# Perceiver layer with a selective-scan block: opening fused into cross-attention, and one of four channel pairs convolved on the matrix engine

### What is the reference?

```python
x = x + xattn(layernorm(x), ctx)      # 16 batches x 128 queries, 2048 keys, 16 heads, width 512
x = x + mamba_block(layernorm(x))     # below; then its own MLP
x = x + expert_ffn(layernorm(x))

xz = Z @ in_proj_w.T;  x, z = split(xz)                    # inner width 1024 = 4 pairs of 2 x 128 channels
x  = silu(causal_depthwise_conv(x, conv_w) + conv_b)       # 4 taps
dt, B, C = split(x @ x_proj_w.T)
dt = softplus(dt @ dt_proj_w.T + dt_proj_b)                # relu(t) + log(1 + exp(-|t|))
h_t = exp(dt * A) * h_(t-1) + dt * B * x;  y = h . C + x * D
out = (y * silu(z)) @ out_proj_w.T
```

### Which lines change?

The query projection moves into the attention block. Its operands use memory that attention needs later (`v_sb`, `k_hi`, `k_lo`, `probs`); x is double-buffered, four PSUM banks take the transposes, the next four batches are turned between the second and third product of a step, and POOL adds the output bias `bo` to x there and stores it. The attention weights and the first context block are loaded and split meanwhile. In the state-space block `bo` is no longer added; the two head products of the front go to two banks. The rounding of 1 + e goes from DVE to POOL in the steps, and in the front rounding, its error, the first dt and first dt*u go from POOL to DVE. Of the four channel pairs the last is copied by ACT to `u` and convolved on PE by diagonal matrices of its four taps, in four accumulating products per 128 channels, and SiLU with the bias reads PSUM. Three z half-projections move by a unit or three.

```diff
-    project_queries(nc, i["x"], i["xattn_wq"], i["xattn_bq"], q_dram)
-def cross_attention(nc, ctx_t, wk_t, wv_t, bk, bv, q_dram, attn_dram, heads):
+def cross_attention(nc, x, wq_t, bq, ctx_t, wk_t, wv_t, bk, bv, bo, q_dram, attn_dram, x_dram, heads):
@@ sync
+            load_x(0)
+            sp.dma_start(wq, ...).then_inc(wq_loaded, 16)
+            load_x(1)
+            sp.dma_start(bo_rows, bo.partition_broadcast(P)).then_inc(bo_loaded, 16)
...
+            load(0, 0)
+            for i in range(q_steps):
+                sp.wait_ge(bo_added, i + 1)
+                sp.dma_start(x_out_v[i], x_sb[i % 2]).then_inc(x_stored, 16)
+                if i + 2 < q_steps:
+                    sp.wait_ge(x_stored, (i + 1) * 16)
+                    load_x(i + 2)
+                store_queries(i)
@@ vector
+            normalise(0)
+            dve.wait_ge(wq_loaded, 16)
+            dve.tensor_copy(wq_hi, wq).then_inc(wq_high, 1)
+            low_queries(0)
+            dve.wait_ge(wq_high, 1)
+            dve.tensor_tensor(wq_lo, wq, wq_hi.bitcast(F32), ALU.subtract).then_inc(wq_low, 1)
+            normalise(1)
+            low_queries(1)
+            split_weights(0, wk_loaded, wk_hi, wk_lo)
+            normalise(2)
+            low_queries(2)
+            split_weights(1, wv_loaded, wv_hi, wv_lo)
+            normalise(3)
             high_part(0, 0)
+            low_queries(3)
@@ tensor
+            turn_queries(0)
+            for i in range(q_steps):
+                project_queries(i, 0)
+                project_queries(i, 1)
+                if i + 1 < q_steps:
+                    turn_queries(i + 1)
+                project_queries(i, 2)
+                project_queries(i, 3)
@@ mamba: units, and gpsimd
-    PE_IN_Z, PE_OUT = (14, 15, 16, 17, 20, 22, 24, 25), (27, 29, 31)
+    PE_IN_Z, PE_OUT = (14, 16, 17, 18, 20, 22, 24, 25), (27, 29, 31)
-    DVE_SUM, DVE_X1, DVE_CONV, DVE_M = 4, (3, 5), (12, 13, 14, 16), (25, 27)
+    DVE_SUM, DVE_X1, DVE_CONV = 4, (3, 5), (12, 13, 14)
+    PE_CONV = 15
+    taken = pairs - 1
             def rounding_error(j, h):
+                pool.wait_ge(exp_ready, j * 2 + h + 1)
+                pool.tensor_tensor(pool_wait_taker[:], zeros[:, 0:1], zeros[:, 0:1], ALU.add)
+                pool.tensor_scalar(e_round[h], e_neg[h], 1.0, -1.0, ALU.add, ALU.add).then_inc(rounded, 1)
                 pool.wait_ge(rounded, j * 2 + h + 1)
                 pool.tensor_tensor(e_neg[h], e_neg[h], e_round[h], ALU.subtract).then_inc(low_ready, 1)
-                    if not last and m == POOL_BO:
-                        add_bo(j)
@@ scalar
+            def copy_last(j, par):
+                act.wait_ge(x_product, (j + 1) * pairs)
+                act.copy(u[:, par, 2 * taken:, :],
+                         work[:, x_bank(taken), :].rearrange("p (c t) -> p c t", t=T)).then_inc(x_copied, 1)
             def silu_u(j, par):
-                act.wait_ge(x_taken, (j + 1) * pairs)
                 for h in range(2):
-                    hc = slice(h * half, (h + 1) * half)
-                    ins = act.activation(u[:, par, hc, :], u[:, par, hc, :], ACT.Silu)
+                    act.wait_ge(x_taken, j * taken + (2, taken)[h])
+                    hc = slice(h * half, min((h + 1) * half, 2 * taken))
+                    act.activation(u[:, par, hc, :], u[:, par, hc, :], ACT.Silu)
+                act.wait_ge(convolved, j + 1)
+                for cc in range(2):
+                    c = 2 * taken + cc
+                    ins = act.activation(u[:, par, c, :], work[:, x_bank(taken), cc * T:(cc + 1) * T], ACT.Silu,
+                                         bias=conv_b_sb[:, c:c + 1])
                 ins.then_inc(u_ready, 1)
@@ vector
-            def round_sum(j, h):
+            def rounding_error(j, h):
                 dve.wait_ge(exp_ready, j * 2 + h + 1)
                 dve.tensor_scalar(e_round[h], e_neg[h], 1.0, -1.0, ALU.add, ALU.add).then_inc(rounded, 1)
+                dve.wait_ge(rounded, j * 2 + h + 1)
+                dve.tensor_tensor(e_neg[h], e_neg[h], e_round[h], ALU.subtract).then_inc(low_ready, 1)
...
-                    if m in DVE_M:
-                        round_sum(j, DVE_M.index(m))
@@ tensor
+            def convolve_last(j, par):
+                pe.wait_ge(x_copied, j + 1)
+                for cc in range(2):
+                    out = by_batch(work[:, x_bank(taken), cc * T:(cc + 1) * T])
+                    x_in = by_batch(u[:, par, 2 * taken + cc, :])
+                    for shift in range(taps):
+                        ins = pe.matmul(out[:, :, shift:], tap_diag[:, cc, taps - 1 - shift], x_in[:, :, 0:seq - shift],
+                                        start=(shift == 0), stop=(shift == taps - 1), skip_group_check=True)
+                ins.then_inc(convolved, 1)
...
+                        if m == PE_CONV:
+                            convolve_last(j, 1 - par)
```

More of the change, by code:

```diff
@@ L39, in leave @@
         self.base, self.n = 0, before + per_iteration * iterations
[L42 to L201, removed]
-                pe.wait_ge(xn_lo_ready, (i + 1) * group + 2)
-                pe.wait_ge(weights_split, 2)
-                for g in range(chunks):
-                    if g >= 2:
-                        pe.wait_ge(q_ready, i * chunks + g - 1)
-                    cols = slice(g * P, (g + 1) * P)
-                    for n, (w, a) in enumerate(((wq_hi, xn_hi), (wq_lo, xn_hi), (wq_hi, xn_lo))):
-                        for k in range(chunks):
-                            ins = pe.matmul(q_ps[:, g % 2, :], w[:, k, cols], a[:, k, :],
-                                            start=(n == 0 and k == 0), stop=(n == 2 and k == chunks - 1))
-                    ins.then_inc(product_ready, 1)
-            run_steps(pe, body)
@@ L238, in cross_attention @@
     PROJ, MAX = 1, 3
+    group = 4
+    q_steps = batches // group
+    T = group * queries
+    assert q_steps == 4 and x.shape == (batches, queries, width)
     with ExitStack() as ctx:
@@ L264, in cross_attention @@
         ones_f = sb("ones_f", [P, hd])
-        bk_sb, bv_sb = sb("bk_sb", [P, chunks]), sb("bv_sb", [P, chunks])
+        bk_sb, bv_sb, bq_sb = sb("bk_sb", [P, chunks]), sb("bv_sb", [P, chunks]), sb("bq_sb", [P, chunks])
+        eps, minus_half = sb("q_eps", [P, group]), sb("q_minus_half", [P, group])
+        wait_taker = sb("q_wait_taker", [P, 1])
+        stats, moments = sb("q_stats", [P, group, 6]), sb("q_moments", [P, group, 2])
+        rstd = sb("q_rstd", [P, group])
+        wq = v_sb[:, 2 * chunks:3 * chunks, :]
+        q_out = v_sb[:, 3 * chunks:4 * chunks, :].rearrange("p b (g t) -> p b g t", t=queries)
+        wq_hi, wq_lo = (k_lo[:, n, :].rearrange("p (k o) -> p k o", o=width) for n in range(2))
+        xn_hi = [k_hi[:, par, :].rearrange("p (k t) -> p k t", t=T) for par in range(2)]
+        xn_lo = [k_hi[:, 2 + par, :].rearrange("p (k t) -> p k t", t=T) for par in range(2)]
+        x_sb = [probs[:, 2 * par:2 * par + 2].rearrange("p n j d -> p (n j) d") for par in range(2)]
+        xn = prob_sums[:]
+        bo_rows = out_sb[:].rearrange("p g t -> p (g t)")
         scores = ctx.enter_context(nc.psum_tensor("scores", [P, BANKS, QW], F32))
         misc = scores[:, 0, :]
+        turned_ps, q_ps = scores[:, 0:group, :], scores[:, group:group + 2, :]
         proj = scores[:, PROJ:PROJ + 2, :]
@@ L288, in cross_attention @@
         attn_ready, attn_stored = sem("attn_ready"), sem("attn_stored")
+        wq_loaded, x_loaded = sem("q_weights_loaded"), [sem("q_x_even_loaded"), sem("q_x_odd_loaded")]
+        wq_high, wq_low = sem("q_weights_high"), sem("q_weights_low")
+        stats_ready, moments_ready, rstd_ready = sem("q_stats_ready"), sem("q_moments_ready"), sem("q_rstd_ready")
+        xn_ready, turned = sem("q_xn_ready"), sem("q_turned")
+        xn_hi_ready, xn_lo_ready = sem("q_xn_hi_ready"), sem("q_xn_lo_ready")
+        product_ready, q_ready = sem("q_product_ready"), sem("q_ready")
+        q_stored = sem("q_stored")
+        bo_loaded, bo_added, x_stored = sem("q_bo_loaded"), sem("q_bo_added"), sem("q_x_stored")
         block = ctx.enter_context(nc.Block())
         ctx_v = ctx_t.rearrange("b (k p) s -> b p k s", p=P)
+        x_v, x_out_v = (t.rearrange("(s b) t d -> s t b d", b=group) for t in (x, x_dram))
+        q_v = q_dram.rearrange("(s b) p g t -> s p b g t", b=group)
         def block_cols(s):
@@ L311, in load, with load_x, store_queries @@
                 sp.dma_start(c_raw[:], ctx_v[b, :, :, block_cols(s)]).then_inc(ctx_loaded, 16)
-            load(0, 0)
+            def load_x(i):
+                sp.dma_start(x_sb[i % 2], x_v[i]).then_inc(x_loaded[i % 2], 16)
+            def store_queries(i):
+                sp.wait_ge(q_ready, (i + 1) * chunks)
+                sp.dma_start(q_v[i], q_out).then_inc(q_stored, 16)
+            load_x(0)
+            sp.dma_start(wq, wq_t.rearrange("(k p) o -> p k o", p=P)).then_inc(wq_loaded, 16)
+            load_x(1)
```

(178 more changed lines are left out.)

25 lines of the change are left out of this document (9 added, 16 removed).

### What does the profiler show before the change?

One profiled execution on the slowest core, in us unless ns is written; L12 is line 12 of the kernel. 1 busy time (PEld: TensorE's weight loads), 2 busy tenths in 40 slices (PEclk: granted clock), 3 DMA queues, 4 the chain that ended last, 5 costly groups with the idle time before them and its releaser, 6 DMA issues. The chain is left out here.

```text
span 4181.1 us, 85247 instructions
## 1 busy us (share of the span) xinstructions
PE 3875.4 (93%) x34816; PEld 2803.6 (67%) x34816; DVE 2889.5 (69%) x3028; ACT 1712.3 (41%) x3437; POOL 1166.0 (28%) x546
## 2 busy tenths in 40 slices
PE   6899999999999999999999978888888888599998
PEld 4677777777777777777777755454445543288776
DVE  3576676667667666766776656999999999764433
ACT  2144234324423432442343235666666666322221
POOL 0110110111011011101111106766786678420000
PEclk8999999999999999999999988999999999899999
DMA  2110101011010101001010021110211011120000
GB/s 106 61 37 25 44 27 37 32 36 36 27 44 27 37 32 36 31 31 44 27 35 34 24 100 56 52 56 14 61 56 56 19 52 46 58 86 25 30 20 16
DMA packets 92165, 175.02 MB, mean 42 GB/s; under 512 B 7825, under 2 KB 12305, under 8 KB 91826
## 3 DMA queue, kind: packets, MB, share of 16 engines
q1 hardware_dynamic: 91826, 169.88, 12.5%
HBM read 148.63 MB, written 21.23 MB: 41 GB/s over the span
## 5 line engine op out<-in xcount | busy, mean ns | idle before, releaser
L353 POOL TENSOR_TENSOR c_lo<-c_raw,c_hi 128x2048 fp32r<-128x2048 f32 x64 | 294.6, 4604 | 1991.0 <-DVE c_hi L413 1991.0
L963 POOL TENSOR_TENSOR b_drive<-b_dt_u,b_bc 128x1024 f32<-128x1024 f32 x256 | 601.4, 2358 | 256.6 <-PE b_y L1371 256.3
L464 DVE TENSOR_TENSOR prob_sums<-prob_sums,probs 128x1024 f32<-128x1024 f32 x480 | 566.7, 1222 | 113.7 <-ACT probs L385 113.7
L1371 PE MATMUL b_y<-b_drive,b_ident 128*128 128x512 f32 x1024 | 504.8, 620 | 146.0 <-DVE b_drive L1236 145.8
L437 DVE TENSOR_REDUCE max_parts<-scores 128x2 f32<-128x1024 f32 x512 | 602.1, 1219 | 40.5 <-PE scores L561 40.5
L385 ACT ACTIVATE probs<-scores 128x512 f32<-128x512 f32 x1024 | 529.1, 604 | 213.6 <-PE scores L592 213.6
L1225 DVE TENSOR_TENSOR_SCAN b_decay<-b_decay,b_drive 128x1024 f32<-128x1024 f32 x256 | 585.8, 2288 | 29.8 <-POOL b_drive L963 21.5
L429 DVE SCALAR_TENSOR_TENSOR k_lo<-scores,bk_sb,k_hi 128x512 fp32r<-128x512 f32 x256 | 192.3, 751 | 552.8 <-ACT k_hi L370 552.8
L1371 PEld LDWEIGHTS b_y<-b_drive,b_ident 128*128 128x128 f32 x1024 | 187.2, 193 | 388.3 <-DVE b_drive L1236 232.0
L370 ACT ACTIVATE k_hi<-scores,bk_sb 128x512 fp32r<-128x512 f32 x256 | 176.3, 689 | 627.9 <-PE scores L513 627.9
L1103 ACT ACTIVATE b_decay<-b_dt,b_a 128x254 f32<-128x254 f32 x1024 | 425.0, 461 | 0.4
(11 more groups left out here) (217 smaller groups left out, 6306.8 us busy)
## 6 DMA issues: line engine op xcount, KB each, us to landing
c_raw<-in_ctx SPq DMA_DIRECT2D x64, 1024.0 KB, 5.0
b_bc<-bc_scratch SPq DMA_DIRECT2D x128, 256.0 KB, 4.3
q_x<-in_x SPq DMA_DIRECT2D x4, 1024.0 KB, 6.4
q_scratch<-q_out SPq DMA_DIRECT2D x4, 1024.0 KB, 4.6
q_raw<-q_scratch SPq DMA_DIRECT2D x16, 256.0 KB, 2.6
attn_scratch<-attn_out_sb SPq DMA_DIRECT2D x16, 256.0 KB, 2.0
b_attn<-attn_scratch SPq DMA_DIRECT2D x8, 512.0 KB, 6.2
b_x<-in_x SPq DMA_DIRECT2D x8, 512.0 KB, 7.3
```

The source lines that it names most:

```text
L353: pool.tensor_tensor(c_lo[:, slot], c_raw[:], c_hi[:, slot].bitcast(F32), ALU.subtract).then_inc(c_lo_ready, 1)
L464: dve.tensor_tensor(part, part, probs[:, u % 4], ALU.add).then_inc(summed, 1)
L963: pool.tensor_tensor(drive[:, m % 4], dt_u[:, 2 * p:2 * p + 2, :].unsqueeze(1).to_broadcast([P, SG, 2, T]), bc[:, g, 0].unsqueeze(2).to_br ...
L1371: ins = pe.matmul(y_ps[:], ident[:], drive[:, m % 4, s].rearrange("p c t -> p (c t)"), start=False, stop=(g == groups - 1 and s == SG - 1) ...
```

### How fast was the old version?

| | |
|---|---|
| measured time, median of 3 | 4182.89 us (4180.56 to 4186.31) |
| the profiled execution | 4183.24 us, span 4181.1 us |
| busy share PE, DVE, ACT, POOL | 93%, 69%, 41%, 28% |
| granted PE clock, whole span | 0.981 |
| last query product, first operation of the attention block | 92.04 us, 98.47 us |
| state-space units, 2546 to 3560 us (1014 us) | PE busy 883.56, DVE 963.62, ACT 660.87, POOL 752.98 us |

### Did it help?

Run time stayed within half a per cent, down by 0.34%.

| | before | after |
|---|---|---|
| measured time, median of 9 | 4183.57 us | 4168.76 us (4166.31 to 4173.01) |
| ratio | | 0.9966, 95% interval 0.9956 to 0.9976 |
| profiled span, granted PE clock | 4181.1 us, 0.981 | 4166.3 us, 0.982 |

The account below looks back on a forecast made before the run. It took DVE as the limit in the seven steady steps and waits as the opening's cost. Opening 38, front 5 and steps 10 us (about 1.4 a step) sum to 53, so 4130 us, 8 times in 10 between 4106 and 4154.

Parts of the forecast that it names:

- the term for POOL: Steady steps: POOL, nearly full there, gets two roundings of about 2.3 us, less one bias add; put at 2.5 us a step.
- The other side of the forecast: Steps: new PE and POOL work lies wholly on the chain, each grows 8 us, ending near 4196 us; slower: 0.03.
- The opening: Start of attention: LayerNorm overlapped with products brings the first key product from 112.98 to 75 us; gives 38 us.
- The front: State-space front: no bias add, less head-product waiting, roundings and first dt on DVE, last pair in series; 5 us gained.
- What DVE loses: Steady steps: DVE loses one of four pairs (six of 0.475 us) and two roundings (2.45, 1.65 us); 6.9 us a step.
- The convolution on PE: Steady steps: eight 256-column products on PE, where DVE already waits before its gate product; takes about 3 us back.

### Why was the prediction wrong?

The kernel took 4168.8 us where 4130 was forecast, with 4106 to 4154 as the range. It is faster, as said, but by 15 us and not 53.

**Main cause.** The change moves the two roundings of 1 + e of every pipelined step of the state-space block from DVE to POOL. (A step has 32 units; in each POOL makes `drive` and DVE scans it.) With these alone put back on DVE the changed kernel took 4138.0 us instead of 4168.8, so the move costs about 31 us; with the fourth channel pair convolved on DVE it costs 25 us (4142.2 against 4166.9). POOL has no gap around a step's end, and DVE's scans there wait for the `drive` that POOL makes: 62.1 us in all with both roundings on POOL, 32.5 and 29.8 us with one of them, 7.0 us with none.

**The step that failed** was the term for POOL: "two roundings of about 2.3 us where it is nearly full, less one bias add, and I put 2.5 us on that" a step. In its place DVE's waits for POOL grew from 8.9 to 62.1 us over the units, 7.6 us a step over seven steps. The forecast took 4.1 us of work from DVE and put 2.5 on POOL, a gain of 1.6 us a step. The measured move was a loss of 4.4 (30.7 us over seven steps). The difference of 6.0 us a step, 42 us in all, is slightly more than the whole miss of 39. The 2.5 reads as the net of the work: twice 2.3 us, less 2.36 for the bias add. Two things in it were off:

- The price. A rounding on POOL took 3.64 us and not 2.3, which was the time of a two-input subtraction; a fused two-step add with constants is another operation.
- The bias add. It stood behind the `drive` of unit 3 of a step, too late for the three scans that wait (the last unit's, unit 0's, unit 3's). With it alone left out of the steps, the waits for POOL were 7.1 us against 8.9, and the units not shorter.

At the measured price and without that credit the added work is 7.3 us, and 7.8 as POOL's rows have it, from the small operation ahead of each rounding to the start of its error (2755.05 to 2758.93 and 2774.27 to 2778.16 us). With the roundings on DVE, POOL's gaps in this stretch were 0.63 and 0.85 us, so almost nothing could hide: the waits grew by 7.6.

The other side of the forecast, a step that grows by 8 us because the new work of PE and POOL lies on the chain, had the right mechanism in its POOL half: the seven steps grew from 137.1 to 141.0 us on average. The Trainium skill, page "GPSIMD Engine Reference", section "3.1 Elementwise — side-by-side cycle accounting", has a two-input fp32 add of 2048 elements at 4497 ns on GpSimd and 2293 on VectorE; this trace agrees, with 4608 ns and 2.29 us for 128x2048 subtractions. For the rounding itself the measured 3.64 us is the number to use.

**The opening** was forecast at 38 us and gave 40.4. The size was right, the split partly luck: key products begin at 79.0 us instead of 113.0, which is 34.0 us and not 38, and 6.4 us that the forecast did not have came behind them. Of these, 2.6 came up to the first batch's store, where PE does not fall to the slow pace (a group of four takes 1.07 us at a granted clock of 1.00, before 2.05 us with 0.83 over the stretch), and 3.8 over the other fifteen batches, for a cause that was not looked for.

**The front** was forecast at 5 us and gave 3.9. That is as near as the traces can tell: in four kernels with this same front it took 73.1 to 74.9 us, before 78.4. What each of its parts gave was not measured. The rounding of 1 + e in the front was on DVE before as well (694 ns at 2529.4 us); what moved there from POOL is its error, the first dt and the first dt*u.

**What DVE loses** was sized right: 6.9 us a step were forecast, and the profile shows 43 us less busy time over the seven steps, 6.2 a step. That the roundings on DVE are dear there, 2.45 and 1.65 us where one alone takes 0.69, was taken at face value; that made moving them look worth 4.1 us a step, yet DVE bore that price with less harm than POOL.

**The convolution on PE** was forecast to cost about 3 us a step in waits for PE against the 2.8 us that it saves on DVE. The size holds, the cause does not: with the roundings on DVE the kernel took 4138.0 us with this pair on PE and 4142.2 with it on DVE, which the intervals do not tell apart. Of the 2.67 us saved on DVE in a step, 1.55 turned into a wait for ACT, a term that the forecast put at nothing: a table load, the SiLU of `u`, a second table load and the decays follow each other on ACT without a gap, and DVE now reaches the scan before they end. Only about 0.4 went into the wait for PE ahead of the next gate product, and with six of the eight new PE products left out that wait shrank by just this.

### What carries over to other kernels?

Before moving work off the busiest engine, look at the receiving engine in the very stretch, not at its share of the whole: POOL was 28% busy over the kernel and without a gap where the work was put. Price an operation on another engine by a row of the same operation there; without one, give it a wide range. And count a relieved engine's gain only up to the next wait: here 43 us of work taken from DVE came back as 73 us of waits. Whether POOL could take the roundings in a stretch where it has gaps was not tried.

### What did the runs show of the hardware?

- The fused rounding (add 1, add -1, 128x1024 float32, one input from SBUF) took POOL 3643 ns, a two-input operation of that size about 2355. So one input less was no saving. Whether the second arithmetic step or something else in this instruction makes it dearer was not measured.
- The same rounding took DVE 694 ns while POOL did nothing, and 2451 and 1645 ns in the units, where POOL makes a `drive` of 2.36 us at the same time. With the roundings on DVE, rows of POOL and of DVE in one step:

```profile
2748.78 2.37 POOL L945 TENSOR_TENSOR b_drive<-b_dt_u,b_bc 128x1024 f32<-128x1024 f32 x1 [2.35 <-PE b_y L1394]
...
2757.27 2.36 POOL L945 TENSOR_TENSOR b_drive<-b_dt_u,b_bc 128x1024 f32<-128x1024 f32 x1 [0.85 <-PE b_y L1394]
2759.59 2.80 POOL L914 TENSOR_TENSOR b_dt<-b_dt,b_attn 128x1024 f32<-128x1024 f32 x1
```

```profile
2749.24 2.45 DVE L1184 TENSOR_SCALAR b_attn<-b_x 128x1024 f32<-128x1024 f32 x1
...
2758.53 1.65 DVE L1184 TENSOR_SCALAR b_spare<-b_mix 128x1024 f32<-128x1024 f32 x1
```

  Both roundings end 0.54 to 0.55 us behind the `drive` beside them (2751.69 behind 2751.15, 2760.18 behind 2759.63), whenever they began. The `drive`, begun first, keeps its 2.36 us, and POOL's next operation behind the second takes 2.80 us instead of 2.36.
  The Trainium skill, page "SBUF — State Buffer", section "Who interferes with whom", says that a `tensor_scalar` in a two-port mode and a GpSimd instruction shut each other out for a whole instruction. The rows agree with that for these pairs, within the 0.15 us by which 0.54 is less than the 0.69 of a rounding alone; the mode is not in the trace.
- In the opening a DVE subtraction of 128x512 with both inputs in SBUF took 4.98 us (63.33 to 68.31 us) beside a POOL operation of 4.78 that ended at 67.75; before, with POOL idle, it took 0.69. The multiply of the units, with one input in PSUM, took 1.21 to 1.23 us in all 256 cases, in 192 of which POOL worked beside it.
